# Group statistics in one product, square roots of image 0 on ScalarE, and values filled before queries

**Trace summary.** The page is one execution under the profiler, slowest core; times in us unless marked ns, Lnnn a source line. Parts: engine busy times, 40 slices in busy tenths (PEclk is TensorE's granted clock), DMA queues, the critical chain, the costliest instruction groups (busy, mean ns, idle before and its releaser), DMA issues.

```text
span 1055.9 us, 27879 instructions; the slowest of 8 cores (1042.7 to 1055.9 us)
## 1 busy us (share of the span) xinstructions
PE 926.2 (88%) x10676; PEld 609.4 (58%) x10676; DVE 676.8 (64%) x2221; ACT 633.6 (60%) x2059; POOL 245.3 (23%) x197
## 2 busy tenths in 40 slices
PE   1774888999989898999989998999999989999987
PEld 0542356665666565666656565656666556666654
DVE  7334547745578757755587758755577856566674
ACT  3220338665556667755655758755655756777785
POOL 4595000254720000226540000116650000000000
PEclk9985788999999899999999999999999989999999
DMA  7040022303114014213023104222012103222230
GB/s 184 15 104 1 1 50 49 62 3 75 33 26 93 15 37 104 50 37 76 8 44 78 37 15 113 51 51 51 1 51 61 27 9 80 51 51 54 55 81 28
DMA packets 58860, 53.13 MB, mean 50 GB/s; under 512 B 10196, under 2 KB 55960, under 8 KB 58728
## 3 DMA queue, kind: packets, MB, share of 16 engines
q1 hardware_dynamic: 57380, 50.64, 20.8%
q10 hardware_dynamic: 1348, 0.71, 0.3%
HBM read 31.11 MB, written 20.28 MB: 49 GB/s over the span
## 4 chain that ended last, share of the span: by engine, by line
PE 60%; DVE 14%; ACT 8%; issue 5%; POOL 5%; DMA 4%; SPq 3%; ACTq 0%; DVEq 0%; POOLq 0%
PE bank L1142 9%; PE bank L1003 8%; PE bank L1131 8%; PE bank L1035 7%; PE bank L989 6%; PE bank L1108 6%; PE bank L1084 5%; PE bank L997 4%; POOL nrm L534 3%; DVE msc L723 3%; ACT prob L572 3%; DMA value_map<-vst 3%; ACT probT L580 2%; SPq L460 2%; DVE prob L953 2%
## 5 line engine op out<-in xcount | busy, mean ns | idle before, releaser
L572 ACT ACTIVATE prob<-msc,nmx 128x196 f32<-128x196 f32 x588 | 263.5, 452 | 218.6 <-PE bank L1142 142.2
L723 DVE CUSTOM_DVE_ANT_0 msc<-bank,bmask 128x196 f32<-128x196 f32 x588 | 177.0, 356 | 107.7 <-PE bank L1131 106.8
L534 POOL TENSOR_TENSOR nrm<-nrm,nhalf 112x16 f32<-112x16 f32 x56 | 161.6, 2901 | 34.4 <-DVE nrm L901 34.4
L580 ACT ACTIVATE probT<-bank 112x512 f32<-112x512 f32 (+1 forms) x296 | 167.0, 579 | 2.3 <-PE bank L1142 1.8
L1142 PE MATMUL bank<-id_s,prob 128*112 128x128 f32 x1176 | 166.4, 286 | 0.0
L989 PE MATMUL bank<-xband,qk_s 96*128 96x448 f32 x336 | 145.9, 563 | 7.1 <-DVE xband L712 7.1
L953 DVE TENSOR_TENSOR prob<-prob,rden 128x784 f32<-128x784 f32 x148 | 144.4, 976 | 5.1
L1035 PE MATMUL bank<-wq,xtok 97*112 97x288 f32 x448 | 130.3, 430 | 11.6 <-POOL xtok L525 4.6
L1142 PEld LDWEIGHTS bank<-id_s,prob 128*112 128x112 f32 x1176 | 129.0, 137 | 14.4 <-issue 1.7
L1131 PE MATMUL bank<-kpad,qwin 32*64 32x196 f32 x2352 | 136.5, 344 | 0.5 <-DVE nmx L723 0.5
L1108 PE MATMUL bank<-probT,vring 112*32 112x64 f32 (+1 forms) x4704 | 106.6, 227 | 27.1 <-ACT probT L580 16.6
(11 more groups left out here) (125 smaller groups left out, 975.1 us busy)
## 6 DMA issues: line engine op xcount, KB each, us to landing
vring<-value_map SPq DMA_DIRECT2D x256, 73.5 KB
value_map<-vst SPq DMA_DIRECT2D x56, 168.0 KB
out<-xbuf SPq DMA_DIRECT2D x56, 168.0 KB, 2.0
xbuf<-in_x SPq DMA_DIRECT2D x12, 672.0 KB, 5.8
xbuf<-in_x SPq DMA_DIRECT2D x4, 336.0 KB, 7.0
mask_scratch<-in_table SPq DMA_DIRECT2D x48, 1.5 KB
wq<-in_w1t ACTq DMA_DIRECT2D x2, 192.0 KB
mask_scratch<-bmask SPq DMA_DIRECT2D x1, 294.0 KB
```

What stands on the lines that cost most here:

```text
L534: nc.gpsimd.tensor_tensor(q, q, nhalf[0:TOK, 0:1].broadcast_to([TOK, 16]), ALU.pow).then_inc(s_root.sem, 1)
L572: last = nc.scalar.activation(prob[:, n % PROBS, j, 0:NK], msc[:, n % SCORED, j, :], ACT.Exp, bias=nmx[:, n % SCORED, j:j + 1], scale=-1.0 ...
L580: nc.scalar.activation(probT[:, d % 2, 0:m], psT[d % 2][0:KA, 0:m], ACT.Copy).then_inc(s_trs.sem, 1)
L723: last = nc.vector.tensor_tensor_reduce(out=msc[:, n % SCORED, j, :], in0=psS[j][:, NK * (n % 2):NK * (n % 2) + NK], in1=bmask[:, pair, :] ...
```

**Starting point.**

- time, median of 3 runs: 1059.86 us (1057.67 to 1122.64)
- profiled execution: its own time: 1057.72 us
- its span (slowest core): 1055.9 us; cores 1042.7 to 1055.9
- TensorE / VectorE / ScalarE / GpSimd busy: 88% / 64% / 60% / 23%
- granted clock, mean of each core: 0.954 to 0.971
- chain that ended last: PE 60%, DVE 14%, ACT 8%, issue 5%, POOL 5%, DMA 4%

**Reference program.**

```python
# x: (32, 192, 56, 56) float32
x = x + L0(gn(x))      # gn: 32 groups of 6 channels, (x - mean) / sqrt(var + 1e-5)
x = x + L1(gn(x))
# L0, for each of 8 heads (32 channels) and each 28x28 quarter of the image:
xq, val = conv1x1(x, W1, b1), conv1x1(x, Wv, bv)          # 192 -> 256 channels
centers, center_values = 2x2 mean pools of xq and of val   # 4 centres
sim = sigmoid(beta + alpha * cos(centers, xq))             # norms clipped at 1e-12
mask = one_hot(argmax over the 4 centres); sim = sim * mask
agg = (sim @ val + center_values) / (mask.sum(-1) + 1)
out = conv1x1(sim^T @ agg, W2, b2)
# L1, 6 heads of 32 channels: every pixel attends to its 7x7 window (zero padded)
attn = softmax(q * 32**-0.5 . k_window + bias_table); out = proj(attn . v_window)
```

**Change tried.**

- Both products of a group statistic (`mean`, then `var` after more VectorE work) become one job with two products, one of the sums and one of the square sums. The offset of the true mean from the stand-in is now the same for a whole group: a small new job `shift` puts the stand-in mean through the group matrix. It enters the variance as minus its square.
- VectorE empties `mean` ahead of its other side jobs and of the second half of the step, and normalises band 0 at the end of step 32 rather than in step 33. ScalarE takes some squares and the exponentials of the similarities at other places of a step.
- For image 0 the norms are square roots on ScalarE, one instruction for chunks 0 to 3 and one for 4 to 6, and then a maximum and a reciprocal on VectorE. Images 1 to 3 keep the powers on GpSimd.
- Values of bands 0 and 1 are filled before the queries and keys (`qk`, third index 0 or 2 for queries and 1 or 2 for keys) of these bands, which come later. `proj` comes last among a step's attention jobs.

The core of the diff (declarations are left out):

```diff
-COSINES, SIGMOIDS, MINIMA, FIRSTS_OF, MASKS = (18, 23), (19, 23), (20, 24), (21, 25), (22, 25)
+COSINES, MINIMA, FIRSTS_OF, MASKS = (18, 23), (20, 24), (21, 25), (22, 25)
+
...
+    put(ADDED[0] + 1, 0, "shift", 0)
     put(MEAN0, 0, "mean", 0)
-    put(MEAN0, 2, "var", 0)
     put(CENTRE, 2, "centres")
...
         put(OUT + n // 4, 1, "out0", n)
+        if n % 8 == 1:
+            put(OUT + n // 4, 1, "shift", 1 + n // 8)
     put(MEAN1, 0, "mean", 1)
-    put(MEAN1, 2, "var", 1)
     return at
 
...
-    for step, job in ((HEAD - SS, ("qk", 0, 0)), (HEAD - SS + 1, ("qk", 0, 1)), (HEAD - SS + 1, ("qk", 1, 1)),
-                      (HEAD - SS + 2, ("qk", 0, 2)), (HEAD - SS + 2, ("v", 0, 0)), (HEAD - SS + 3, ("v", 0, 1)),
-                      (HEAD - SS + 3, ("v", 1, 0)), (0, ("v", 1, 1)), (0, ("qk", 1, 2)), (1, ("qk", 2, 1)),
-                      (1, ("qk", 1, 0)), (2, ("qk", 2, 2)), (4, ("qk", 2, 0)), (4, ("v", 2, 0)), (5, ("v", 2, 1))):
+    for step, job in ((HEAD - SS, ("v", 0, 0)), (HEAD - SS, ("v", 0, 1)), (HEAD - SS + 1, ("v", 1, 0)),
+                      (HEAD - SS + 1, ("v", 1, 1)), (HEAD - SS + 2, ("qk", 0, 1)), (HEAD - SS + 2, ("qk", 0, 0)),
+                      (HEAD - SS + 3, ("qk", 1, 1)), (0, ("qk", 0, 2)), (0, ("qk", 1, 0)), (1, ("qk", 1, 2)),
+                      (1, ("qk", 2, 1)), (2, ("qk", 2, 2)), (4, ("qk", 2, 0)), (4, ("v", 2, 0)), (5, ("v", 2, 1))):
...
+        own.sort(key=lambda job: job[0] == "proj")
...
                     chunk(img, c)
-                    inverse_norms(img, c - 2)
-                inverse_norms(img, TT - 2)
-                inverse_norms(img, TT - 1)
+                    if img:
+                        inverse_norms(img, c - 2)
+                if img:
+                    inverse_norms(img, TT - 2)
+                    inverse_norms(img, TT - 1)
...
+                lay = cluster(g)
+                if lay:
+                    own, k = lay
+                    for n in range(4):
+                        if k == OUT + 1 + n:
+
+                            act.wait_ge(s_emp["dve"].sem, EMPTIED["out0", own, 4 * n + 3])
+                            squares(own, 2 * PIECES + 2 * n + 1, [(n // 2, 2 * (n % 2) + 1)])
...
-                lay = cluster(g)
                 if lay:
-                    own, k = lay
-                    for n in range(4):
-                        if k == OUT + 1 + n:
-
-                            act.wait_ge(s_emp["dve"].sem, EMPTIED["out0", own, 4 * n + 3])
-                            squares(own, 2 * PIECES + 2 * n + 1, [(n // 2, 2 * (n % 2) + 1)])
+                    for part, (lo, hi) in enumerate(PARTS):
+                        if k == COSINES[part] + 1:
+                            if own == 0 and part == 0:
+                                act.wait_ge(s_neg.sem, 1)
+                            act.wait_ge(s_z.sem, s_z.at(own, part + 1))
+                            some = cosv[:, lo:hi, :].rearrange("p c n -> p (c n)")
+                            nc.scalar.activation(some, some, ACT.Exp, bias=NBETA, scale=NA).then_inc(s_e.sem, 1)
                 for job in first:
...
-                    for n, at in enumerate((1, 2, 3, MEAN0 - 1)):
+                    for n, at in enumerate(SQUARED):
                         if k != at:
                             continue
                         if n == 0:
-                            act.wait_ge(s_shift.sem, s_shift.at(own, 1))
-                            act.wait_ge(s_x[own % 2][0].sem, 16 * (own // 2 + 1))
-                        for group in ((1,), (2,), (3,))[n - 1] if n else ():
-                            act.wait_ge(s_x[own % 2][group].sem, 16 * (own // 2 + 1))
+                            act.wait_ge(s_emp["dve"].sem, EMPTIED["shift", own, 0])
+                        act.wait_ge(s_x[own % 2][n].sem, 16 * (own // 2 + 1))
                         squares(own, 2 * n, [(0, n), (1, n)])
                     for n in range(4):
                         if k == OUT + n:
 
                             if n % 2 == 0:
-                                act.wait_ge(s_shift.sem, s_shift.at(own, 2 + n // 2))
+                                act.wait_ge(s_emp["dve"].sem, EMPTIED["shift", own, 1 + n // 2])
                             act.wait_ge(s_emp["dve"].sem, EMPTIED["out0", own, 4 * n + 1])
                             squares(own, 2 * PIECES + 2 * n, [(n // 2, 2 * (n % 2))])
                     for part, (lo, hi) in enumerate(PARTS):
-                        if k == SIGMOIDS[part]:
-                            if own == 0 and part == 0:
-                                act.wait_ge(s_neg.sem, 1)
-                            act.wait_ge(s_z.sem, s_z.at(own, part + 1))
-                            some = cosv[:, lo:hi, :].rearrange("p c n -> p (c n)")
-                            nc.scalar.activation(some, some, ACT.Exp, bias=NBETA, scale=NA).then_inc(s_e.sem, 1)
+                        if own == 0 and k == COSINES[part] - 1:
+
+                            act.wait_ge(s_nd.sem, 2 * hi)
+                            nc.scalar.activation(nrm[:, 32 * lo:32 * hi], nrm[:, 32 * lo:32 * hi], ACT.Sqrt).then_inc(s_norms.sem, 1)
 
         @block.vector
...
                 won, top = by4(mask[:, 128 * lo:128 * hi]), most[:, 0:n]
                 done = 7 * part
                 if stage == "cosines":
-                    dve.wait_ge(s_root.sem, s_root.at(img, 2 * hi))
+                    if img:
+                        dve.wait_ge(s_root.sem, s_root.at(img - 1, 2 * hi))
+                    else:
+                        dve.wait_ge(s_norms.sem, part + 1)
+                        nc.vector.tensor_scalar(norms, norms, 1.0e-12, None, ALU.max).then_inc(s_inverse.sem, 1)
+                        dve.wait_ge(s_inverse.sem, 2 * part + 1)
+                        nc.vector.reciprocal(norms, norms).then_inc(s_inverse.sem, 1)
+                        dve.wait_ge(s_inverse.sem, 2 * part + 2)
                     dve.wait_ge(s_emp["act"].sem, EMPTIED["feat", img, hi - 1, 3])
                     nc.vector.scalar_tensor_tensor(sims, wide(norms), 1.0e12, sims, ALU.min, ALU.mult).then_inc(s_z.sem, 1)
...
-                    nc.vector.tensor_scalar(nmean[:, :], ps[0:HC, 0:2], -1.0, None, ALU.mult).then_inc(s_nmean.sem, 1)
-                    nc.vector.tensor_tensor(off[:, :], ps[0:HC, 0:2], nshift[:, :], ALU.add).then_inc(done, 1)
-                    dve.wait_ge(done, EMPTIED[job])
-                    dve.wait_ge(s_dsum.sem, s_dsum.at(img, g + 1))
-                    nc.vector.scalar_tensor_tensor(offh[:, :], off[:, :], NPIX / 2.0, dsum[:, :], ALU.mult, ALU.subtract)\
-                        .then_inc(s_off.sem, 1)
+                    nc.vector.tensor_tensor(off[:, :], ps[0:HC, 0:2], nshift[:, :], ALU.add).then_inc(s_off.sem, 1)
+                    nc.vector.tensor_reduce(veps[:, g, :], ps[0:HC, 2:2 + 2 * PIECES].rearrange("p (t k) -> p t k", t=2),
+                                            AX.X, ALU.add).then_inc(s_moment.sem, 1)
                     dve.wait_ge(s_off.sem, s_off.at(img, g + 1))
-                    nc.vector.scalar_tensor_tensor(ssq[:, :, PIECES], offh[:, :], 2.0, off[:, :], ALU.mult, ALU.mult)\
-                        .then_inc(s_dev.sem, 1)
-                elif kind == "var":
-                    g = job[2]
-                    nc.vector.tensor_reduce(veps[:, g, :], ps[0:HC, 0:2 * (PIECES + 1)].rearrange("p (t k) -> p t k", t=2),
-                                            AX.X, ALU.add).then_inc(done, 1)
-                    dve.wait_ge(done, EMPTIED[job])
-                    nc.vector.tensor_scalar(veps[:, g, :], veps[:, g, :], EPS, None, ALU.add).then_inc(s_veps.sem, 1)
+                    nc.vector.scalar_tensor_tensor(off2[:, :], off[:, :], -1.0, off[:, :], ALU.mult, ALU.mult).then_inc(s_off2.sem, 1)
+                    nc.vector.tensor_scalar(nmean[:, :], ps[0:HC, 0:2], -1.0, None, ALU.mult).then_inc(done, 1)
+                    dve.wait_ge(s_moment.sem, s_moment.at(img, g + 1))
+                    dve.wait_ge(s_off2.sem, s_off2.at(img, g + 1))
+                    nc.vector.scalar_tensor_tensor(veps[:, g, :], veps[:, g, :], EPS, off2[:, :], ALU.add, ALU.add)\
+                        .then_inc(s_veps.sem, 1)
+                elif kind == "shift":
+                    n = job[2]
+                    if n == 0:
+                        nc.vector.tensor_scalar(nshift[:, :], ps[0:HC, 0:2], -NPIX / (POOL * POOL), None, ALU.mult)\
+                            .then_inc(done, 1)
+                    else:
+                        nc.vector.tensor_scalar(nshift[:, n - 1:n], ps[0:HC, 0:1], -NPIX / (16.0 * FOLD), None, ALU.mult)\
+                            .then_inc(done, 1)
                 elif kind == "centres":
                     if img == 0:
...
-                for a, at in enumerate((1, 2, 3, MEAN0 - 1)):
+                for a, at in enumerate(ADDED):
                     if k != at:
                         continue
```

(67 more changed lines are left out.)

**Estimate beforehand.** GpSimd was taken to bound image 0's first layer, TensorE the steady part. Terms of 18 + 3 + 8 + 4 = 33 us, counted as 31 because removed waits partly return, gave 1029 us, range 1013 to 1042.

**Outcome.** Change in run time: -2.2%.

The changed kernel takes 1035.73 us (median of 4 runs, 1035.31 to 1036.04); the kernel before took 1059.68 us beside it. The ratio is 0.978, with a 95% interval of 0.9761 to 0.9799: 24 us less. Executions in which the cores of one die showed a lower clock are left out of every ratio and mean here.

A forecast was written before the change was run, and what follows sets the result against it.

The forecast's parts named there:

- About 18 us off the path: Image 0, first layer: without GpSimd's serial powers the cosines come near 74 us instead of 92.84, about 18 us less.
- 3 of clock: Image 0: TensorE idles less and should keep more of its clock, an estimated 3 us.
- 8 us net: Steady part: one product, earlier squares and values first attack 17.9 us of TensorE waits; new waits leave 8 us.
- the right waits: Steady part, three images: TensorE waits of 7.5 and 3.3 us for split statistics and 7.1 us for value strips.
- The combined product at the head of its step: Steady part: it waits for squares and stalls the two banks' alternation; with other stalls and a lower clock, 1062 us.
- The late keys: Band 1's last keys come one step before their scores and stall the banks' alternation; part of the 1062 us case.
- About 4 us: Image 0: earlier values take about 4 us from TensorE's wait for the first strips.

**Why the prediction came near the time and missed the terms.**

The forecast was 1029 us (1013 to 1042) and the time was 1035.7, so direction and range held. Its terms failed in opposite ways: those for image 0 were too large, the one for the steady part was too small.

**The main cause of the result.** The largest gain comes from three moves of small work around the group statistic: the last squares ahead of the exponentials on ScalarE, the mean emptied at once by VectorE, and band 0 normalised one step earlier. With these three alone put back, the kernel took 1057.49 us, 21.8 above the changed kernel and within 0.3% of the one before. Before, TensorE waited 2.50 us for the last square at the second statistic of each of images 1 to 3, and on core 1 another 0.94 us for the band behind the first of these; its granted clock then read 0.50 for 8 us, in 7 of which it was busy. After, neither the waits nor the fall is there. In the three stretches that follow these statistics TensorE lost 13.4 us to the clock before and 0.6 after (mean of the cores; an estimate, half of its busy time at 0.50).

The moves alone would have won more. Along one path the parts add up: without the moves and with the old statistic (two products, a stand-in mean per channel) the kernel took 1041.3 us, 18.4 less than before, which is the rest of the change; with the moves put in 1024.6 (0.9669 of before, 0.9636 to 0.9703), 16.7 less again; and with the single product, which is the changed kernel, 1035.7, 11.1 more. So the statistic that the change is named after costs time. Of the rest, the roots on ScalarE are worth 9.4 us (with GpSimd's powers put back the kernel took 1045.16 us). With the old order of values and queries it took 1045.32 us, 9.6 more, but this is the slowest core alone: the mean core took 1030.8 us in both. The other placements of the change (the exponentials of the similarities, `proj` last) were not tried alone, nor the three moves one by one.

**"About 18 us off the path" in image 0, and 3 of clock.** This step failed. The mechanism was right, GpSimd's powers bounded the chunks and left the chain, but the first layer of image 0 ended only 0.7 us earlier in the mean of the cores. Taking the roots back costs 9.4 us, so their own term was sized at twice its worth. The forecast ran seven chunks at 5.14 us and put all of the root behind them. On core 4 after the change the chunks took 47 us, from 37.8 to the last evacuation at 85, and not 36. The first chunk takes longer than the others (8.5 us). The root and the exponential of the first four chunks stand among the chunks in ScalarE's order, each with a table load of 1.28 us, so the last two chunks took 16 us and not 10. The last chunk's products took 7.4 us, most of it at half clock, where they take 4.15 at full clock; they had been as slow before (7.22 us on core 0). The 3 us for a better clock did not come: up to the second statistic of image 0 TensorE lost 11.4 us to the clock before and 11.3 after. It idled over 10 us in the arg max in either kernel, and the clock read 0.50 behind it.

**A cost that the forecast did not see.** The stand-in mean of image 0 needs a product now, and it came behind a fill and two pool sums of VectorE. The first squares of image 0 started at 15.37 instead of 10.96 us on core 0. With that product one step earlier the kernel took 1032.37 us, 3.4 less. The diff showed this in the step at which the job is put.

**"8 us net" for the steady part.** This step failed the other way: behind image 0 the mean core won 16.7 us. It named the right waits, 17.9 us of them, but cut them by half for new waits that came in part only, and it priced a wait of TensorE at its own length. The three stretches that follow a second statistic won 8.2, 7.7 and 6.2 us, of which 12.8 in sum had been lost to the clock. A wait there had also cost the clock: on core 1, four groups of products behind it took 3.32, 1.58, 1.08 and 1.65 us, where the same groups take 1.67, 0.90, 0.66 and 1.09 at full clock, which is 3.3 us.

**"The combined product at the head of its step" as a risk.** It was real, but at the first statistic of an image and not at the second. TensorE waits there 1.35 us for the last square and its clock falls: in the three stretches between first and second statistic it lost 7.6 us to the clock, where before it lost 2.1, and with two products in the new places 2.6. The late keys, named beside it, cost 0.8 us once in the list of waits.

**"About 4 us" for the values of image 0.** The stretch from its second statistic to the next image's first is 1.7 us shorter, and with the old order put back it was no longer (55.7 against 56.1 us), so the order won nothing there. Before, TensorE waited 3.1 us for the first strips (core 0); after, it does not, but it waits 2.5 us for VectorE's work ahead of the scores (core 1).

**The total.** The mean core of the profiled executions won 19 us where the forecast counted 31, and the time of the slowest core won 24. That the total came near is luck in part: image 0 was put at 21 us and gave 0.7, the values of image 0 at 4 and gave 1.7, and the steady part at 8 and gave 16.7.

Not settled: how much of the 9.6 us of the value order is its own. The stretches after a second statistic account for 5.4, the mean core for none.

**What to carry to other kernels.**

A wait of the busiest engine costs more than its length where the clock falls behind it; look at the granted clock of the stretches that follow a wait before pricing its removal. When two small dependent products are joined into one, see what stood between them: it may have been cover for the second one's operand. And where a function needs another table on an engine which also empties banks, look at who waits for the banks meanwhile: here TensorE waited 2.12 us. Whether the end of the stage would have been the better place for it, no run here tried.

**What the hardware showed that was not expected.**

The same program takes different times on different cores of one execution by the granted clock alone. In the kernel with queries ahead of values, the stretch between the two statistics of image 0 took 95.1 to 95.6 us on five cores, 99.2 on one, and 104.8 and 105.1 on two. The two kinds part at one place. Core 4 (95.5 us):

```profile
70.00:80.00 10.00, 7.24 (x33) 4.70 (x32) 6.33 (x12) 4.57 (x15) 2.06 (x3) 1.00 0.98 234
...
100.00:110.00 10.00, 7.05 (x28) 3.91 (x28) 5.02 (x15) 1.78 (x3) 0.00 (x0) 1.00 0.01 2
```

Core 1 (104.8 us):

```profile
70.00:80.00 10.00, 7.89 (x27) 5.06 (x26) 5.31 (x11) 4.03 (x12) 2.46 (x4) 0.72 0.97 256
...
100.00:110.00 10.00, 7.75 (x93) 5.69 (x85) 3.62 (x9) 0.00 (x0) 0.00 (x0) 0.50 0.00 0
```

After the same short waits (2.1 us once, and 1.7 to 1.9 in sum) one core kept its clock at 1.00 and the other fell. Around the arg max, a wait of 10.9 us on both, the clock was low on both, for 14 us on core 4 and for 31 on core 1. Since the time is that of the slowest of eight cores, a stage with such idle places pays for the worst of eight. So a difference of a few us in the time should be read beside the cores' means: here 1030.8 us of mean span stood behind 1045.3 us of time, and in the changed kernel 1030.8 behind 1035.7.
